# Scoring six tiles during the turning stage, row statistics in two halves, and expert weights loaded last, in a two-block kernel

**Profiler page.** One profiled execution on the slowest core, in us unless ns is written; L12 is line 12 of the kernel. 1 busy time (PEld: TensorE's weight loads), 2 busy tenths in 40 slices (PEclk: granted clock), 3 DMA queues, 4 the chain that ended last, 5 costly groups with the idle time before them and its releaser, 6 DMA issues. The chain is left out here.

```text
span 1604.2 us, 37719 instructions
## 1 busy us (share of the span) xinstructions
PE 1333.0 (83%) x13415; PEld 996.6 (62%) x13511; DVE 1272.8 (79%) x2845; ACT 871.5 (54%) x1599; POOL 116.9 (7%) x76
## 2 busy tenths in 40 slices
PE   0679998999999999999989999437666766788887
PEld 0556775777777777777757777325454544566666
DVE  4886317998989898989987889478777884799996
ACT  0664226777777777777757777302221211566664
POOL 2000000000000000000021222200000000122221
PEclk9769998999999999999998999667888889799998
DMA  8000003433434334334322555632222001111110
GB/s 237 1 0 0 6 5 89 121 120 114 124 113 122 118 116 116 118 120 118 118 75 67 156 150 147 225 121 82 83 82 82 30 30 40 49 59 59 59 51 27
DMA packets 122285, 142.45 MB, mean 89 GB/s; under 512 B 8768, under 2 KB 78752, under 8 KB 121120
## 3 DMA queue, kind: packets, MB, share of 16 engines
q1 hardware_dynamic: 118704, 134.81, 27.7%
q10 hardware_dynamic: 3440, 5.79, 1.0%
HBM read 106.49 MB, written 34.08 MB: 88 GB/s over the span
## 5 line engine op out<-in xcount | busy, mean ns | idle before, releaser
L1029 ACT ACTIVATE glu_a<-moe_a,b1s 128x512 f32<-128x512 f32 x256 | 176.5, 689 | 146.7 <-PE moe_a L930 122.5
L1034 ACT ACTIVATE b_raw<-moe_b,b1s 128x512 f32<-128x512 f32 x256 | 176.4, 689 | 0.8 <-PE moe_b L930 0.8
L1082 DVE TENSOR_TENSOR glu_a<-glu_a,gate_row 128x512 f32<-128x512 f32 x256 | 175.1, 684 | 0.0
L1074 DVE SCALAR_TENSOR_TENSOR glu_a<-glu_a,b_raw 128x512 f32<-128x512 f32 x256 | 175.0, 684 | 0.1
L928 PE MATMUL moe_a<-x_hi,w_hi 128*128 128x512 f32 x256 | 148.3, 579 | 4.7 <-DVE w_lo L1091 4.7
L1065 DVE TENSOR_SCALAR b_raw<-b_raw 128x512 f32<-128x512 f32 x256 | 108.2, 423 | 49.4 <-ACT b_raw L1034 36.8
L948 PE MATMUL moe_y<-glu_a,w2s 128*128 128x512 f32 x256 | 131.6, 594 | 1.5 <-DVE glu_a L1082 1.3
L930 PE MATMUL moe_a<-x_hi,w_lo 128*128 128x512 f32 x256 | 101.2, 395 | 0.0
L930 PE MATMUL moe_b<-x_hi,w_lo 128*128 128x512 f32 x256 | 101.2, 395 | 0.0
L929 PE MATMUL moe_a<-x_lo,w_hi 128*128 128x512 f32 x256 | 100.6, 393 | 0.0
L929 PE MATMUL moe_b<-x_lo,w_hi 128*128 128x512 f32 x256 | 100.4, 392 | 0.0
(11 more groups left out here) (264 smaller groups left out, 3110.1 us busy)
## 6 DMA issues: line engine op xcount, KB each, us to landing
gate_row<-gate_scratch SPq DMA_DIRECT2D x256, 256.0 KB, 3.2
kq_in<-kq_scratch SPq DMA_DIRECT2D x8, 1024.0 KB, 7.3
acc<-in_L_attn_inputs SPq DMA_DIRECT2D x8, 512.0 KB, 9.9
kq_scratch<-q_out SPq DMA_DIRECT2D x16, 256.0 KB, 2.9
xq_scratch<-qT SPq DMA_DIRECT2D x16, 256.0 KB, 2.0
v_scratch<-v_out SPq DMA_DIRECT2D x16, 256.0 KB, 2.3
k_scratch<-k_out SPq DMA_DIRECT2D x16, 256.0 KB, 2.8
k_rows_scratch<-k_rows SPq DMA_DIRECT2D x16, 256.0 KB, 3.2
```

The costliest lines, as they stand in the source:

```text
L1029: act.activation(glu_a[e % 4][:, :], ps_a[u][:, :], ACT.Gelu_apprx_sigmoid, bias=w["b1"][:, 0, e:e + 1]).then_inc(a_glu, 1)
L1034: act.activation(b_raw[u][:, :], ps_b[u][:, :], ACT.Identity, bias=w["b1"][:, 1, e:e + 1])\
L1074: dve.scalar_tensor_tensor(a, a, GLU_LIMIT, b_raw[u][:, :], ALU.min, ALU.mult)\
L1082: dve.tensor_tensor(a, a, gate_row[e % 4][:, :], ALU.mult).then_inc(weighted, 1)
```

**Timings so far.**

- median of 3 runs: 1603.38 us (1598.05 to 1604.43)
- the profiled execution: 1606.37 us
- span of its profile: 1604.2 us
- busy over the span: PE 83%, DVE 79%, ACT 54%, POOL 7%
- setup, to the first turning instruction: 39.6 us
- turning stage: 82.0 us
- token stage: 129.3 us

**Reference program.**

```python
# layer norm of each row, then attention over 512 learned keys and values
w = einsum("bld,nd->bln", xm, key)                   # xm: the normalised rows
normed = w / sqrt(sum(w*w, -1)) * sqrt(512)
x1 = x + xm + einsum("bln,nd->bld", gelu(normed), value)
# experts: 16 experts, the 4 with the highest logits, softmax over those
logits = rms(x) @ wg + bg
vals, idx = top_k(logits, 4); gates = softmax(vals)
t = sum over e of gates[e] * (glu(xn @ w1[e] + b1[e]) @ w2[e] + b2[e])
```

**Modification.**

- Setup takes statistics of the first four batches only (32 columns). `bn_stats` of the other four, their variance and `rs`/`rr` are made in the turning stage (`second_half`), eight `bn_stats` in each of rounds 0 to 3 and the rest in rounds 4 to 6; the two roots there are powers on POOL (`late_root`).
- SP's list in setup is the eight batches, then value, w1, w2, b2, counted by a semaphore of their own (`late`), for which the first scores wait. The key, b1, norm scale, wg and bg go first on ACT's list. The raw weights of the second block have a semaphore that is waited for only before they are rounded (fourth round of the tokens); the folding on POOL waits for its seven loads only.
- The per-tile root and reciprocal (ACT, DVE) become one power on POOL (`invert`).
- In the turning stage, the scores, gelu, mix and addition of tiles 0 to 5 are made beside the turning of later tiles, with a lag of four rounds: in rounds 5, 7, ... 15 the scores of a tile, in rounds 6, 8, ... 16 its mix. They have two score banks and one result bank; in return z and the scaled turned rows have one buffer each instead of two.
- The token stage has ten tiles left. It turns two tiles' gates in a round, in rounds 4 to 11, straight from `cum2` without the copy of before; the weights are turned in rounds 6, 7 and 8.
- Both stages are written out in full, without a loop.
- The turning stage's semaphores are cleared with those of setup: 36 in place of 21.

The diff, cut to its core:

```diff
+def written_out(tiles, stages):
+    most = max(lag for lag, _ in stages)
+    for s in range(tiles + most):
+        for lag, stage in stages:
+            if 0 <= s - lag < tiles:
+                stage(s - lag, (s - lag) % 2)
...
-        sp_loads, act_loads = 16 * (4 + 1 + 1 + 3), 16 * (3 + 3 + 1 + HEADS + 1 + 6 + 1)
+        first_loads, conv_loads = 16 * 5, 16 * (3 + 3 + 1)
...
-                sp.dma_start(key_rows[:, :, :], key.rearrange("(c p) d -> p c d", p=P)).then_inc(loaded, 16)
-                sp.dma_start(w["value"][:, :, :], value.rearrange("(c p) d -> p c d", p=P)).then_inc(loaded, 16)
-                sp.dma_start(w1_raw[:, :, :], w1.rearrange("e h f -> h e f")).then_inc(loaded, 16)
-                sp.dma_start(w["w2"][:, :, :], w2.rearrange("e i h -> i e h")).then_inc(loaded, 16)
-                sp.dma_start(b1_raw[:, :], b1).then_inc(loaded, 16)
-                sp.dma_start(w["b2"][:, :], b2).then_inc(loaded, 16)
+                sp.dma_start(w["value"][:, :, :], value.rearrange("(c p) d -> p c d", p=P)).then_inc(w["late"], 16)
+                sp.dma_start(w1_raw[:, :, :], w1.rearrange("e h f -> h e f")).then_inc(w["late"], 16)
+                sp.dma_start(w["w2"][:, :, :], w2.rearrange("e i h -> i e h")).then_inc(w["late"], 16)
+                sp.dma_start(w["b2"][:, :], b2).then_inc(w["late"], 16)
...
-                for b in range(BATCH):
+                for b in range(BATCH // 2):
...
+                def second_half(t, u):
+                    cols = slice(HALF_SUBS, NSUB)
+                    rs, st = w["rs"][:, cols], w["st"]
+                    if t < BATCH // 2:
+                        dve.wait_ge(w["x_loaded"][BATCH // 2 + t], 16)
+                        for j in range(HALF_SUBS + SUBS * 2 * t, HALF_SUBS + SUBS * 2 * (t + 1)):
+                            dve.bn_stats(st[:, j, :], acc[:, j, :]).then_inc(counted, 1)
+                    if t == 4:
+                        ...
+                        dve.tensor_scalar(diff[:, :], var[:, :], EPS, None, ALU.add).then_inc(late_to_root, 1)
+                    if t == 5:
+                        dve.wait_ge(late_rooted, 1)
+                        ...
+                    if t == 6:
+                        dve.wait_ge(late_rooted, 2)
+                        ...
...
-                sweep(dve, TILES, [(0, centre), (1, norms), (1, scale)])
+                written_out(TILES, [(0, centre), (1, norms), (1, scale), (LAG, add), (0, second_half)])
...
+                def invert(t, u):
+                    pool.wait_ge(l2_ready, t + 1)
+                    wait_free(pool, xs_ready, t, 1)
+                    pool.tensor_tensor(inv[u][:, :], l2[u][:, :], w["minus_half"][:, 0:1].to_broadcast([P, SUBS]),
+                                       ALU.pow).then_inc(rooted, 1)
...
+                written_out(TILES, [(1, invert), (0, late_root)])
...
-                sweep(act, TILES, [(0, static_copy), (0, keep_m), (1, take_root), (0, residual), (3, keep_s)])
+                written_out(TILES, [(3, keep_s), (0, static_copy), (0, keep_m), (0, residual), (LAG, gelu)])
...
+                def score(t):
+                    tile = t // 2
+                    pe.wait_ge(s_kept, tile + 1)
+                    if tile == 0:
+                        pe.wait_ge(w["late"], 16 * 4)
+                    for c in range(PC):
+                        if c >= 2 or not (t < 2):
+                            pe.wait_ge(gelued, tile * PC + c - 1)
+                        pe.matmul(ps_w[c % 2][:, :], w["keyT"][:, P * c:P * c + P],
+                                  f["xsT"][:, bass.ds(TILE * tile, TILE)], start=True, stop=True).then_inc(scored, 1)
...
-                sweep(pe, TILES, [(1, project_z), (0, turn_m), (2, turn_s)])
+                written_out(TILES, [(1, project_z), (0, turn_m), (2, turn_s), (LAG, score_or_mix)])
...
-        TURN_WEIGHTS = (5, 6, 7)
+        TURN_WEIGHTS = (6, 7, 8)
+        MIXED_HERE = TILES - EARLY
+        GATES_FROM = 4
+        ROUNDS = max(MIXED_HERE + 2, GATES_FROM + TILES // 2)
...
+                for s in range(ROUNDS):
+                    if s < MIXED_HERE:
+                        score(s)
+                    for tile in gate_tiles(s)[:1]:
+                        turn_gates(tile)
+                    if 0 <= s - 1 < MIXED_HERE:
+                        mix(s - 1)
+                    for tile in gate_tiles(s)[1:]:
+                        turn_gates(tile)
+                    turn_weights(s)
```

More of the change, by code:

```diff
@@ L189, in two_blocks_kernel @@
             setup_sems=[],
+            late=ctx.enter_context(nc.semaphore("late_loads")),
+            x_loaded=[ctx.enter_context(nc.semaphore(f"x_loaded{b}")) for b in range(BATCH)],
+            raw_loaded=ctx.enter_context(nc.semaphore("raw_loads")),
             acc=keep("acc", [P, NSUB, DIM]),
@@ L503, in turn_pass, with over @@
         acc = w["acc"]
-        scale_chain = sem("turn_scale_chain")
         CHAIN = 2
+        LAG = 4
+        def over(t, last):
+            return t > last
         @nc_block(nc)
@@ L549, in scale @@
                 def scale(t, u):
-                    chain = Chain(dve, scale_chain, t)
                     dve.wait_ge(rooted, t + 1)
-                    chain.step(dve.reciprocal(inv[u][:, :], root[u][:, :]))
                     wait_free(dve, s_turned, t, 1)
@@ L636, in tokens_pass @@
         room = sb("room", [P, NSUB])
-        gate_tile = [sb(f"gate_tile{i}", [P, SUBS, EXPERTS]) for i in range(2)]
         gateT = [sb(f"gateT{i}", [EXPERTS, TILE]) for i in range(2)]
@@ L699, in share @@
                     chain.step(dve.reciprocal(room[:, :], room[:, :]))
-                    chain.step(dve.tensor_tensor(cum2[:, :, :], cum2[:, :, :], spread(room[:, :]), ALU.mult))
-                def gates(t, u):
-                    for tile, piece in enumerate((find_fourth, count_ties, choose, share)):
-                        if isinstance(t, int) and t == tile:
-                            piece()
-                def gate_copy(t, u):
-                    wait_free(dve, g_turned, t, 1)
-                    dve.tensor_copy(gate_tile[u][:, :, :], cum2[:, bass.ds(SUBS * t, SUBS), :])\
-                       .then_inc(gate_copied, 1)
@@ L771, in _, with score @@
+                for s in range(MIXED_HERE):
+                    if s == 3:
+                        exponential()
+                    gelu(s)
             @block.tensor
             def _(pe):
-                def score(t, u):
+                def score(n):
+                    tile = EARLY + n
                     for c in range(PC):
-                        if not (isinstance(t, int) and t == 0):
-                            pe.wait_ge(gelued, (t - 1) * PC + c + 1)
+                        if n >= 1:
+                            pe.wait_ge(gelued, (n - 1) * PC + c + 1)
```

244 lines of the change are left out of this document (163 added, 81 removed).

**Outcome.** New time over old: 0.9859, so faster.

The changed kernel takes **1580.5 us** (median of 4 runs, 1579.63 to 1583.05) against 1602.53 us for the kernel before on the same chip (median of 4, 1598.05 to 1604.43). The ratio is 0.9859, with a 95% interval of 0.9838 to 0.988: faster by 1.4%, or 22 us. The forecast was 1588 with a range of 1577 to 1598. The profiled execution of the new kernel has a span of 1579.1 us, against 1604.2.

A forecast was written before the change was run, and what follows sets the result against it. The prediction had the turning stage wait on a chain through DVE and the token stage on PE. Setup -8.0, turning +30.1, tokens -40.5 and later +1.4 gave -17.0 us, so 1588 us, range 1577 to 1598.

The forecast's parts named there:

- Setup: Stage before the turning: minus 8.0 us, with the turning starting at 31.6 instead of 39.6.
- (c): End of setup: SP held by an issue behind large loads until about 31.0; the candidate chosen.
- (a): End of setup: DVE's own list of statistics, chain and copies is through at 23.0.
- SP isn't held: Rival for setup: it ends with DVE at 23.6, another 8 us, total 1580; chance 0.16.
- Turning: Turning stage: plus 30.1 us, 112.0 instead of 81.95.
- Rounds 5 and 6: Turning stage: POOL's late roots of 5.5 us each make DVE take 8 us a round instead of 4.6.
- PE's turning work in a round: Turning stage: PE's three products take 2.5 us a round at the full clock.
- the rival of the half clock: Turning stage: PE's clock stays low; 1645 at half clock throughout. Chance 0.06 slower, 0.10 for mixed clock, 1592 to 1603.
- Tokens: Token stage: minus 40.5 us, 88.8 instead of 129.3, with six rounds of 7.00 fewer.
- added waits: Token stage: PE waits 1.2 us once and 1.3 twice behind the second gate's copy, plus 3.8 us.
- The rival of a chain between DVE and PE: Token stage: each pair of gates costs a full wait of 0.77, plus 6 us, total 1594; chance 0.08.
- Later: After the token stage: clearing 36 semaphores instead of 21 at 0.09 each, plus 1.4 us.

The follow-up runs named there:

- e5: The changed kernel with SP's loads of value, w1, w2 and b2 issued in the turning stage instead of setup: 1578.85 us, ratio 0.9824.
- e8: e5 with POOL's products of the convolution's weight folding replaced by memsets, so later numbers differ: 1573.35 us, one run.
- e4: The changed kernel with only the load of b2 put ahead of w1 and w2 in SP's list: 1575.9 us, ratio 0.9828.
- e7: The changed kernel with the tile's root on ACT and the reciprocal on DVE again, late roots still on POOL: 1597.55 us, ratio 0.9951.
- e9: The changed kernel with late roots in quarters of 16 columns and the gelu table loaded at the start of ACT's turning list: 1580.67 us, ratio 0.9854.

**Why the prediction was right, point by point.**

**Setup: right, mechanism and size** (31.15 for 31.6). Choice (c), SP's held issue, was the one that ended it: held till 30.70, forecast 31.0. e5 removed it and showed 24.29, where (a), DVE's own end, had been put at 23.0 and 23.6. The doubled small instructions beside POOL's folding cost 1.3 us by e8, and no row of before had them side by side; the rest of DVE's list was 0.6 shorter than I had taken it, which leaves 0.7.

**The rival "SP isn't held" named 1580, and 1580.5 was measured.** It is nonetheless wrong: SP was held for 5.72 us and the setup was only 0.45 shorter than forecast. The 8 us that the result is below the forecast lie in the other terms. A total that agrees with a rival says nothing for it until its stage does.

**The Trainium skill's sentence** that initiating a DMA is usually a small part of it ("DMA: Bandwidth & Descriptors", Issuing engines are not separate DMA queues) didn't hold here for the issues of 3.56 and 5.72 us after (b2 landed 9.9 us after its issue began), and of 5.70 in e5. The same load took 1.14 of 4.6 us in e4, where the expert weights come behind it.

**Turning: right in kind, 4.9 us too long.** T is its start.

- To round 5: T + 28.8 for T + 28.3.
- Rounds 5 and 6, each held by a late root of POOL's, were to take 8 us each; they took 7.85 and 7.82, from centring to centring. A root of 32 columns took 5.47 us, 5.5 estimated between the two forms of the earlier trace rows. POOL's timeline after:

```profile
60.07 5.47 POOL L645 TENSOR_TENSOR rs<-late_diff,minus_half 128x32 f32<-128x32 f32 x1 [2.37 <-DVE late_diff L567]
...
65.50 1.00 POOL L637 TENSOR_TENSOR inv<-l,minus_half 128x4 f32<-128x4 f32 x1
66.60 0.69 DVE L614 SCALAR_TENSOR_TENSOR xs<-xm,inv 128x512 f32<-128x512 f32 x1 [3.35 <-issue]
```

- Round 7 took 5.1 us, 7.2 forecast, but there DVE only ran ahead of PE: PE's product for z, with which its round 8 begins, is at 82.42, T + 51.3, where the forecast has T + 51.5. Up to here the sum was right.
- **The term that was mis-sized is PE's turning work in a round.** I took 0.66 + 0.60 + 1.24 = 2.5 us from the earlier trace rows. But a group's duration runs to the end of its last matmul, and the next group starts before that. By the starts after, z at 94.47, turn_m at 95.44, turn_s at 95.90 and the mix at 96.36, it is 1.89 us. At two rounds a pair that is 1.2 us, nearly all of the difference between 13.35 and 12.05, and four pairs make 5.2 us, more than the whole miss of the stage.
- The end, from the product for z at 130.62, took 7.6 us for 7.15, 0.5 more.
- PE's wait for the first gelu was 1.02, forecast 1.1 to 1.2; the copies and residuals of ACT stood before it as described. The granted clock was 0.50 from 57 us to the first scores at 62.85, 0.80 in the 4 us from there and 1.00 from 66.8 on. It rose with the first scores as argued against the rival of the half clock, though not at once: from 60 to 75 us it is 0.85, where I had named 0.9 from round 5 on. That rival's recorded price doesn't add up: by its own 6.0/G + 0.65 a round has 12.65 us at the half clock and not 11.4, which gives 1660 and not 1645. The forecast doesn't use it.
- POOL's root of four columns costs DVE 0.55 us a round, where I had "at worst 0.3". It doesn't count where PE sets the pace.

**Tokens: 88.0 for 88.8.** The added waits were 0.96, 1.29 and 1.29, 3.5 in all for 3.8. At the start all of the 3 us came, where I had given back half; the timeline after has the first scores at the full clock at once, beside the 10.04 us of the earlier trace rows (which I called the half clock; it was 0.50 from 121 to 127 us only, and 1.00 from 128 on):

```profile
138.24 7.10 PE L921 MATMUL tok_w<-xsT,keyT 128*128 128x512 f32 x16 [1.55 <-PEq L450]
```

The rival of a chain between DVE and PE didn't come: PE's wait of 0.77 stands three times in the tail of the stage and not at every pair of gates.

**Later: -0.5 for +1.4.** ACT's wait for POOL behind the clearing of semaphores, beside the earlier trace rows:

```profile
817.98 1.65 ACT L1501 ACTIVATE xn<-acc,shift,rs 128x128 f32<-128x128 f32 x4 [2.41 <-POOL half L1380]
```

It grew by 0.70 for 15 more semaphores, half of what I had counted: I had divided a wait that holds other things by the count. A price for each isn't shown either, for in e7, with one semaphore more, the same wait was 2.84. The stage itself grew only by 0.1. The rest is scatter (delta rule +0.8, finishing -1.1).

In sum: the span fell by 25.1 instead of 17.0; of the 8.1 between them 4.9 lie in the turning, 1.9 later, 0.8 in the tokens and 0.4 in setup. All four errors have one sign and none made up for another. The result is outside the narrow bounds that I had given the sum, 1582 to 1594; the wide range holds it, by the width that was meant for the rivals, and so far by luck.

**What to carry to other kernels.**

When work moves into a stage with holes, price what is already there by the distances between starts, not by adding group durations, and look at what the clock does as the holes fill: here it went from 0.72 to 0.94 as a mean of the stage, and six tiles that took 39.5 us of the token stage cost 15 us. A small load behind megabytes on one queue can hold an engine for 5.7 us, so put it first, or issue what is needed late from a stage whose end doesn't wait for that queue. Read a change by its stages: each gain that a single experiment added to the change is smaller than the scatter of one unchanged stage (11 us).

**What the runs showed of the hardware that I had not expected.**

**DVE beside POOL's two-input products.** DVE's small SBUF instructions took 0.41 to 0.48 us instead of 0.18 to 0.21, both two-input and one-input ones, while POOL multiplied 128x128 tiles; the statistics (bn_stats, 0.21 each) were not slowed. The Trainium skill has a rule for this ("SBUF — State Buffer", Who interferes with whom): a two-input instruction of DVE contends with a POOL instruction that reads SBUF, and copies and tensor-scalar operations can take the pair too. The instructions that were slowed here are of these kinds, and e8 agrees. By the same section, when DVE works in a mode that takes both ports, the loser is fully blocked for the whole instruction. That the trace doesn't show, though it doesn't tell either whether these copies ran in such a mode: in the kernel after, while POOL's power of 32 columns ran from 67.92 to 73.39, DVE's copies took what they always take:

```profile
67.92 5.47 POOL L648 TENSOR_TENSOR late_var<-late_tmp,minus_half 128x32 f32<-128x32 f32 x1 [1.41 <-DVE late_tmp L572]
...
71.83 0.20 DVE L608 COPY logits<-lg 128x64 f32<-128x64 f32 x1
71.94 0.17 DVE L609 COPY top<-top 128x32 f32<-128x32 f32 x1
```

Nor did the power slow a two-input product of DVE in e9, which should contend by the section's rule and took 0.17 us beside it, as its like did alone (at 65.64):

```profile
73.25 2.89 POOL L651 TENSOR_TENSOR rs<-late_diff,minus_half 128x16 f32<-128x16 f32 x1
...
73.98 0.17 DVE L579 TENSOR_TENSOR rr<-late_var,rs 128x16 f32<-128x16 f32 x1
```

Why the products slow DVE and the power doesn't is left open.

**POOL's power by columns.** 1.01 us for 4 columns, 2.95 for 16, 5.47 for 32, 10.02 for 60: 32 columns in two pieces cost 5.9 instead of 5.5, so cutting it moves the wait without adding much to it.
